# A six-layer decoder on 8 cores: thirteen matmuls of zeros, an epsilon folded into the variance, and later weight loads

### What is the reference?

```python
def _layernorm(x, axis=-1, eps=1e-05):
    m = jnp.mean(x, axis=axis, keepdims=True)
    v = jnp.var(x, axis=axis, keepdims=True)
    return (x - m) / jnp.sqrt(v + eps)

x = _layernorm(x + _L0_attn_ref(x, ...))        # l0: causal attention, 32 heads of 8, ALiBi
x = _layernorm(x + _L0_xattn_ref(x, ctx, ctx))  # x0: cross attention along the channels
x = _layernorm(x + _L0_ffn_ref(x, ...))         # f:  gated FFN, 704 wide
x = _layernorm(x + _L1_attn_ref(x, ...))        # l1: linear attention with decay, 16 heads
x = _layernorm(x + _L1_xattn_ref(x, ctx, ...))  # c:  RMS norm, masked cross attention, gate
x = _layernorm(x + _L1_ffn_ref(x, ...))         # m:  top 2 of 8 rank-16 experts
```

### What was edited?

Four steps of TensorE get matmuls of zeros ahead of them, 13 in all: l0_P0.0 two, x0_S0.0 four, l0_o.1 three, c_kv.1 four. bn_aggr reads three more values, set at the start to 0, 0 and 256 times epsilon, so that the variance comes out with epsilon in it; five of the normalisations then need no addition on GpSimd. The weights from w_qv1 on are issued only when x0's output of batch 0 is there.

```diff
 PE_ORDER = """
-... l0_P0.0:62 bias.0:4 ...
+... l0_P0.0:62*2 bias.0:4 ...
-... x0_S0.0:46 l0_V0a.1:0 ...
+... x0_S0.0:46*4 l0_V0a.1:0 ...
-... l0_o.1:1 x0_mx1.0:0 ... x0_S0.1:64 c_kv.1:1 x0_S1.1:26 ...
+... l0_o.1:1*3 x0_mx1.0:0 ... x0_S0.1:64 c_kv.1:1*4 x0_S1.1:26 ...
@@ SyncE, step of a later weight
+                    if stage == "w_qv1":
+                        wait_x(sp, Of(0), "x0")
                     for to, source in later(stage):
                         sp.dma_start(to, source).then_inc(landed[stage], 16)
@@ GpSimd, rstd
-                by, eps, held, factor = (...) if layer == "c_rms" else (1.0 / D if layer == "l1" else 1.0, LN_EPS, 10, 11)
+                if layer not in ("c_rms", "l1"):
+                    nc.gpsimd.tensor_tensor(st[w.u][:, 11:12], st[w.u][:, 9:10], minus_half, ALU.pow).then_inc(rstd_ready[w.u], 1)
+                    if layer == "c":
+                        wait_use(pool, w, rstd_ready, NORM_USE["c"])
+                        nc.gpsimd.tensor_scalar(st[w.u][:, 16:17], st[w.u][:, 8:9], st[w.u][:, 11:12], -1.0, ALU.mult, ALU.mult).then_inc(shift_ready[w.u], 1)
+                    return
+                by, eps, held, factor = (...) if layer == "c_rms" else (1.0 / D, LN_EPS, 10, 11)
                 nc.gpsimd.tensor_scalar(st[w.u][:, held:held + 1], st[w.u][:, 9:10], by, eps, ALU.mult, ALU.add).then_inc(eps_added[w.u], 1)
@@ VectorE, start
+            for u in range(B):
+                nc.vector.memset(bn[u][:, 6:8], 0.0).then_inc(extra_set, 1)
+                nc.vector.memset(bn[u][:, 8:9], D * LN_EPS).then_inc(extra_set, 1)
+            dve.wait_ge(extra_set, 2 * B)
@@ VectorE, statistics
-                nc.vector.bn_aggr(st[u][:, 8:10], bn[u][:, 0:6]).then_inc(var_ready[u], 1)
+                nc.vector.bn_aggr(st[u][:, 8:10], bn[u][:, 0:9]).then_inc(var_ready[u], 1)
```

More of the change, by code:

```diff
@@ L47 @@
 PE_ORDER = """
-l0_qk0.0:01*9 l0_qk1.0:23 l0_S0.0:46 l0_qk0.1:02 l0_vv.0:3 l0_S1.0:40 l0_mx0.0:6 l0_P0.0:62 bias.0:4 l0_mx1.0:5 l0_qk1.1:01 l0_P1.0:64 l0_S1.1:20
-l0_V0a.0:6 l0_S0.1:42 l0_V0b.0 l0_mx1.1:7 l0_V1a.0 l0_V1b.0 l0_vv.1:7 l0_mx0.1:0 l0_P0.1:42 l0_o.0:1 l0_P1.1:62 x0_S0.0:46 l0_V0a.1:0 l0_V0b.1
-x0_S1.0:24 l0_V1a.1 l0_V1b.1 x0_mx0.0:1 x0_P0.0:62 l0_o.1:1 x0_mx1.0:0 x0_P1.0:24 x0_V0.0:0 x0_S0.1:64 c_kv.1:1 x0_S1.1:26 x0_V1.0 x0_mx0.1:1
+l0_qk0.0:01*9 l0_qk1.0:23 l0_S0.0:46 l0_qk0.1:02 l0_vv.0:3 l0_S1.0:40 l0_mx0.0:6 l0_P0.0:62*2 bias.0:4 l0_mx1.0:5 l0_qk1.1:01 l0_P1.0:64 l0_S1.1:20
+l0_V0a.0:6 l0_S0.1:42 l0_V0b.0 l0_mx1.1:7 l0_V1a.0 l0_V1b.0 l0_vv.1:7 l0_mx0.1:0 l0_P0.1:42 l0_o.0:1 l0_P1.1:62 x0_S0.0:46*4 l0_V0a.1:0 l0_V0b.1
+x0_S1.0:24 l0_V1a.1 l0_V1b.1 x0_mx0.0:1 x0_P0.0:62 l0_o.1:1*3 x0_mx1.0:0 x0_P1.0:24 x0_V0.0:0 x0_S0.1:64 c_kv.1:1*4 x0_S1.1:26 x0_V1.0 x0_mx0.1:1
 x0_P0.1:42 c_kv.0:1 x0_mx1.1:0 x0_P1.1:64 x0_V0.1:0 f_xT.0:2 x0_V1.1 f_gu0.0:4 f_gu1.0:0 f_o.0:3 f_xT.1:2 f_p.0 f_gu0.1:6 f_gu1.1:4 l1_xT.0:5 f_o.1:0
@@ L264, in decoder_kernel @@
         chosen_ready = per_batch("chosen_ready")
+        extra_set = sem("extra_set")
         at_ready, half_ready, gates_full = (per_batch(n) for n in ("at_ready", "half_ready", "gates_full"))
@@ L481, in rstd @@
                 wait_use(pool, w, var_ready, VAR_USE[layer])
-                by, eps, held, factor = ((1.0 + RMS_EPS) / D, RMS_EPS * LN_EPS, 12, 14) if layer == "c_rms" else (1.0 / D if layer == "l1" else 1.0, LN_EPS, 10, 11)
+                if layer not in ("c_rms", "l1"):
[4 more added lines that the diff above has]
+                    return
+                by, eps, held, factor = ((1.0 + RMS_EPS) / D, RMS_EPS * LN_EPS, 12, 14) if layer == "c_rms" else (1.0 / D, LN_EPS, 10, 11)
                 nc.gpsimd.tensor_scalar(st[w.u][:, held:held + 1], st[w.u][:, 9:10], by, eps, ALU.mult, ALU.add).then_inc(eps_added[w.u], 1)
-                wait_use(pool, w, eps_added, NORM_USE[layer])
+                wait_use(pool, w, eps_added, 1 if layer == "c_rms" else 2)
                 nc.gpsimd.tensor_tensor(st[w.u][:, factor:factor + 1], st[w.u][:, held:held + 1], minus_half, ALU.pow).then_inc(rstd_ready[w.u], 1)
-                if layer == "c":
-                    wait_use(pool, w, rstd_ready, NORM_USE["c"])
-                    nc.gpsimd.tensor_scalar(st[w.u][:, 16:17], st[w.u][:, 8:9], st[w.u][:, 11:12], -1.0, ALU.mult, ALU.mult).then_inc(shift_ready[w.u], 1)
             pool.wait_ge(small_loaded, 16)
```

### What does the profiler show before the change?

The page is one execution under the profiler, slowest core; times in us unless marked ns, Lnnn a source line. Parts: engine busy times, 40 slices in busy tenths (PEclk is TensorE's granted clock), DMA queues, the critical chain, the costliest instruction groups (busy, mean ns, idle before and its releaser), DMA issues.

```text
span 118.6 us, 3344 instructions; the slowest of 8 cores (113.0 to 118.6 us)
## 1 busy us (share of the span) xinstructions
PE 98.1 (83%) x1383; PEld 74.6 (63%) x1383; DVE 74.7 (63%) x150; ACT 51.6 (44%) x118; POOL 32.3 (27%) x66
## 2 busy tenths in 40 slices
PE   6798798779597989888899999999899949967720
PEld 2295485357465566666897998898487636746410
DVE  2027952994597367969577753768716741888671
ACT  3133459225902545357287533222377487033400
POOL 7310629941950020020020130310027000065141
PEclk9999999999965699999999999999999996799995
DMA  2975795898468898720000000000000000000002
GB/s 32 282 199 140 212 223 135 213 205 196 192 175 253 281 189 220 237 81 6 6 0 0 0 3 0 0 6 0 6 0 0 0 6 6 0 0 0 0 0 88
DMA packets 5742, 10.64 MB, mean 90 GB/s; under 512 B 992, under 2 KB 3424, under 8 KB 5600
## 3 DMA queue, kind: packets, MB, share of 16 engines
q1 hardware_dynamic: 5184, 9.91, 31.6%
q10 hardware_dynamic: 544, 0.52, 1.4%
HBM read 10.17 MB, written 0.26 MB: 88 GB/s over the span
## 4 chain that ended last, share of the span: by engine, by line
PE 67%; DVE 10%; ACT 8%; issue 7%; DMA 4%; POOL 1%; POOLq 1%; DVEq 0%; ACTq 0%
PE psum L983 15%; PE psum L976 11%; PE psum L1293 8%; PE psum L1122 7%; PE psum L1047 5%; DVE nh L760 4%; DMA w_qk<-in_w_qk 4%; ACT pb L566 4%; PE psum L1022 3%; PE psum L1062 3%; PE psum L1140 2%; PE psum L1036 2%; DVE yb L906 1%; PE psum L1013 1%; PE psum L999 1%
## 5 line engine op out<-in xcount | busy, mean ns | idle before, releaser
L760 DVE TENSOR_REDUCE nh<-psum 128x8 bf16<-128x1024 f32 (+1 forms) x20 | 23.4, 1216 | 3.6 <-PE psum L999 2.1
L484 POOL TENSOR_SCALAR st<-st 128x1 f32<-128x1 f32 x14 | 2.7, 195 | 52.4 <-DVE st L769 41.5
L566 ACT ACTIVATE pb<-psum 128x1024 f32<-128x1024 f32 x8 | 8.0, 1021 | 6.7 <-PE psum L1051 6.7
L533 POOL TENSOR_SCALAR_AFFINE_SELECT pb<-pb 128x1024 f32<-128x1024 f32 x8 | 8.6, 1093 | 7.2 <-ACT pb L566 7.2
L1293 PE MATMUL psum<-xt,w_gu 128*128 128x128 f32 x88 | 10.3, 276 | 0.0
L1293 PEld LDWEIGHTS psum<-xt,w_gu 128*128 128x128 f32 x88 | 10.1, 192 | 0.2 <-issue 0.2
L566 ACT ACTIVATE pb<-psum,small 128x1024 f32<-128x1024 f32 x8 | 8.7, 1114 | 3.4 <-PE psum L1026 3.3
L1122 PE MATMUL psum<-pb,v 128*32 128x128 f32 x192 | 7.8, 301 | 0.5 <-DVE pb L930 0.4
L805 DVE STREAM_TRANSPOSE kz<-psum 128x512 f32<-128x512 f32 x6 | 4.3, 713 | 6.1 <-PE psum L1122 5.0
L487 POOL TENSOR_TENSOR st<-st,small 128x1 f32<-128x1 f32 x14 | 7.7, 552 | 1.2
L798 DVE SCALAR_TENSOR_TENSOR kzb<-psum,small 128x512 bf16<-128x512 f32 x4 | 3.0, 748 | 7.7 <-PE psum L976 7.7
(11 more groups left out here) (164 smaller groups left out, 204.3 us busy)
## 6 DMA issues: line engine op xcount, KB each, us to landing
w_gu<-in_w_gu SPq DMA_DIRECT2D x2, 704.0 KB, 7.2
xo<-in_xo SPq DMA_DIRECT2D x4, 256.0 KB, 4.9
decay<-in_decay SPq DMA_DIRECT2D x1, 1024.0 KB, 8.0
xa<-in_xa SPq DMA_DIRECT2D x6, 128.0 KB, 4.5
w_dn<-in_w_dn SPq DMA_DIRECT2D x1, 768.0 KB, 5.5
w_qk<-in_w_qk ACTq DMA_DIRECT2D x2, 256.0 KB, 4.9
w_v<-in_w_v SPq DMA_DIRECT2D x2, 256.0 KB, 5.0
w_qkc<-in_w_qkc SPq DMA_DIRECT2D x1, 512.0 KB, 4.3
```

The source lines that it names most:

```text
L533: nc.gpsimd.affine_select(by_head, by_head, [[0, 8], [1, 128]], ALU.is_ge, 0.0, base=0, channel_multiplier=-1).then_inc(p_clear[p], 1)
L566: nc.scalar.activation(pb[:, p, :], at_bank(s), ACT.Exp, bias=bias, scale=scale).then_inc(bank_free[s], 1)
L760: nc.vector.tensor_reduce(dst, at_bank(s).rearrange(dims, **kw), AX.X, ALU.max, negate=True).then_inc(bank_free[s], 1)
```

### What were the times without the change?

| | us |
|---|---|
| median of 3 runs | 123.54 (119.96 to 124.42) |
| the profiled execution, slowest core | 120.36 |
| its span (core 3) | 118.6 |
| spans of the 8 cores | 113.0 to 118.6 |
| TensorE busy on core 3 | 98.1 (83%) |
| VectorE busy | 74.7 (63%) |
| ScalarE busy | 51.6 (44%) |
| GpSimd busy | 32.3 (27%) |

### What was predicted before the run?

The prediction took the chain of waits between about 14 and 47 us to run mostly through TensorE, whose clock differs by core. It summed 123.54 + 1.1 - 2.0 = 122.6 us, range 119.2 to 125.4.

### What happened to the run time?

The edit cost 2.5% of the run time.

The changed kernel took 123.56 us, the median of 4 runs (122.24 to 124.62), beside 122.17 us for the kernel before on the same chip (4 runs, 119.96 to 124.42). The ratio is 1.025, with a 95% interval from 1.014 to 1.037: slower by 1.4 to 3.7%, so a loss clear of noise, though whether it is more than 2% stays open. (Ratios compare executions in which neither half of the chip is held to a lower clock; the medians take in all.)

A forecast was written before the change was run, and what follows sets the result against it.

The forecast's parts named there:

- Zeros regain 2.0 of the 2.8 us of lost clock: On TensorE ahead of x0_S0: four zeros about fill the 1.28 us gap, taking 2.0 us off the slowest core's time.
- the forecast's own sum: For a core that keeps its clock: zeros +1.7 us, epsilon -0.6 us, held weights 0, together +1.1 us.
- The held weights cost 0, they are needed 20 us after they land: Middle of the kernel: weights needed 20 us later than they land, no wait there ends on a transfer, cost 0.
- The strongest way to slower: Rival: dips stay, zeros run at lower clock and cost 3.1 us, no core gains: 126.0 us; slower by over 2%: 0.20.
- The zeros cost 1.7 us (1.5 to 3.1) on a core that keeps its clock: Seven zeros ahead of l0_o.1 and c_kv.1, where TensorE does not wait, cost 1.5 to 3.1 us, taken as 1.7.
- The epsilon gives 0.6 us: One GpSimd operation fewer in five normalisations; two on the chain at the end, 0.26 us each, about 0.6 us goes.

### Why was the prediction wrong?

The main cause of the loss, as far as it is shown, is the zeros: they cost TensorE time and bring back no clock. On the timeline of an undisturbed core (full clock, no stop) they cost 0.85 us. With the folded epsilon alone the kernel took 121.14 us (0.992 of before); with all 13 zeros added to that, 123.67 us (1.023 of before, interval 1.005 to 1.041). Of that difference the traces account for the 0.85 us, 0.77 of it from the four matmuls at c_kv.1 and 0.08 from the two at l0_P0.0. Holding the later weights back costs another 0 to 1.9 us, on cores that run late; without the zeros and with the hold the kernel took 123.33 us (1.012 of before, interval 0.991 to 1.033), so by the time alone its share is not settled. With the hold taken out and the zeros kept it did not get faster.

Point by point:

- **"Zeros regain 2.0 of the 2.8 us of lost clock."** This step failed, and it turned the sign: the regained clock was nothing, and without that term the forecast's own sum is +1.1 us. The forecast read core 3's half clock at 33 us as the result of a 1.28 us gap ahead of x0_S0. The same profile spoke against it: the other cores had the same gap of 1.28 us (core 0 at 30.09 us), and at full clock. With that gap filled, core 3 of the changed kernel still fell to half clock, behind a stop of 2.2 us, and cores 3, 4 and 6 had fallen once before they reached the gap. What stands ahead of half clock is another thing: TensorE waiting for its own code. Over 64 cores of eight profiles, 25 of the 26 with half clock between 15 and 50 us had TensorE standing 0.42 us or more with no semaphore to wait for, ahead of the 212th, 336th or 460th matmul of its list, and went on 1.3 to 1.6 us after a 16 KiB packet of code had ended. (Of the 31 cores without a stop of 0.2 us or more there, one had half clock.) Zeros can't fill such a stop: they are instructions too. Core 3 of the kernel before, from which the forecast was read, is the one without such a stop: what brought its clock down stays open. The size of its loss was read about right, 2.8 us against 2.53 by the distance from l0_mx0.0 to the first up-projection.
- **"The held weights cost 0, they are needed 20 us after they land."** Wrong. The forecast looked at TensorE's uses only. ScalarE centres the l1 output weights between the two halves of the first up-projection, and on core 6 it waited 1.77 us for them, so that the second up-projection came 1.88 us late. With the hold taken out all cores were at 8.37 to 8.39 us; with the output weights and bias alone issued ahead of the hold they were too. The strongest way to slower that the forecast named left this out.
- **"The zeros cost 1.7 us (1.5 to 3.1) on a core that keeps its clock."** Right in kind, double in size: 0.85. The 1.7 is 0.24 each for seven zeros, and that price was about right (0.22 at full clock, 0.42 at half). The count was wrong: the three at l0_o.1 were taken as unhidden from core 3 at half clock, where TensorE does not wait; on a core at full clock it waits 0.47 us there, and they cost nothing. The four at c_kv.1 cost 0.77, and the two at l0_P0.0, counted as free, 0.08.
- **"The epsilon gives 0.6 us."** It gave 0.5: 0.24 us up to the last matmul, and 0.26 behind it; 0.992 of before (0.984 to 1.000).
- **The time.** 122.6 was forecast and 123.56 measured. That it came so near is luck: the forecast was a gain of 0.9 us from a base of 123.54, the median of three runs that spread over 4.5 us, and with one more run the base was 122.17. From there the medians show a loss of 1.4 us.

On an undisturbed core the sum is now 0.85 - 0.5 = +0.35 us. The measured ratio says about 3 us for the slowest core, the medians 1.4. The hold gives part of the rest (0.37 us on the profiled slowest core, 1.88 on the next). In the profiled execution the slowest core was 9.2 us behind an undisturbed one by the first up-projection, with three stops of 2.05, 0.58 and 2.20 us and half clock behind them. Stops of 0.65 to 3.1 us or half clock, mostly together, fell on 3 to 6 of 8 cores in every kernel, before included. That zeros make them longer is not shown: the mean over all cores of all runs rises by 0.6 us with the 13 zeros, not more than their own 0.85. But the median times, which hang on the one slowest core, rise by 2.4, and that excess stays open.

### What carries over to other kernels?

Read slack, and the reason for a fall of the clock, from several cores: what the undisturbed ones also do is not the cause, and a wait that is missing at half clock may be there at full clock. Zeros inside a wait are free and zeros outside it cost their time, but neither helps where the engine stops for want of instructions. A stop that no semaphore explains and that stands at the same place of an engine's instruction count in every version is such a stop; the packets of its instruction queue in the trace tell. Whether spacing out the weight loads between 15 and 30 us, where most of the stops fall, would shorten them was not tried. Before a load is held back, search every engine's list for its first reader, preparing steps (scaling, centring) too, and reckon with the latest core.

### What did the runs show of the hardware?

- TensorE stops for up to 3.1 us, with no semaphore to blame, while weights are being loaded. The long stops inside its steps stood ahead of the 212th, 336th or 460th matmul (124 matmuls, 248 instructions with their weight loads, 256 or 257 with the sequencer's). The profile calls it "issue". Stops of 0.65 us or more happened on 27 of 64 cores, of 0.2 us or more on 33.
- Each of the 51 stops of 0.2 us or more at these places ended 1.3 to 1.6 us after a 16 KiB packet of TensorE's code. The packet of the next block starts 0.5 to 0.8 us (median) after TensorE enters a block where no weights load, and 1.5 to 3.4 us where they do.
- Stop and half clock together put a core 4.5 us behind on average, a stop alone 2.1, half clock alone 2.9.
- A matmul of zeros, 128x128 by 128x512 in bf16, takes 0.22 us start-to-start at full clock and 0.42 at half.
